# Order of the first two chunks' tiles and of the first FFN operands in a quantised cross-attention and FFN kernel

**Trace summary.** One profiled execution on the slowest core, in us unless ns is written; L12 is line 12 of the kernel. 1 busy time (PEld: TensorE's weight loads), 2 busy tenths in 40 slices (PEclk: granted clock), 3 DMA queues, 4 the chain that ended last, 5 costly groups with the idle time before them and its releaser, 6 DMA issues.

```text
span 661.3 us, 8468 instructions
## 1 busy us (share of the span) xinstructions
PE 643.2 (97%) x3094; PEld 297.7 (45%) x3094; DVE 469.8 (71%) x719; ACT 292.8 (44%) x301; POOL 183.6 (28%) x251
## 2 busy tenths in 40 slices
PE   3998999999999999999999999999999999999998
PEld 3543444444444444444444444444444444444444
DVE  4997467997987886677425589859898998655122
ACT  4774793375812146557535193556561311111000
POOL 2377579012423340011001000002242524123121
PEclk9998999999999999999999999999999999999999
DMA  8999981035277979899857363001546676736103
GB/s 301 402 348 255 288 283 64 1 64 110 41 137 207 248 223 274 210 223 238 263 175 161 95 209 119 0 1 32 111 94 115 160 176 120 184 63 163 61 0 128
DMA packets 157066, 104.90 MB, mean 159 GB/s; under 512 B 133856, under 2 KB 134112, under 8 KB 153312
## 3 DMA queue, kind: packets, MB, share of 16 engines
q1 hardware_dynamic: 156880, 104.35, 60.3%
q10 hardware_dynamic: 144, 0.00, 0.0%
HBM read 54.53 MB, written 16.78 MB: 108 GB/s over the span
## 4 chain that ended last, share of the span: by engine, by line
PE 87%; DVE 5%; DMA 3%; SPq 2%; issue 2%; ACT 0%; DVEq 0%; ACTq 0%
PE Y L938 25%; PE Y L1050 23%; PE corr L1050 21%; PE Y L974 17%; DMA KW<-in_ctx 2%; SPq L373 1%; DVE bn L1124 1%; DVE X L1245 1%; SPq L363 1%; DMA XT<-hl 1%; DVE X L1235 1%; DVE XT L1177 0%; DVE stage L1385 0%; DVE XT L1387 0%; PE corr L955 0%
## 5 line engine op out<-in xcount | busy, mean ns | idle before, releaser
L938 PE MATMUL Y<-A,A1T 128*128 128x512 bf16 x1024 | 225.3, 381 | 4.1 <-DVE X L1245 3.0
L938 PEld LDWEIGHTS Y<-A,A1T 128*128 128x128 bf16 x1024 | 99.9, 98 | 127.2 <-issue 7.0
L974 PE MATMUL Y<-KW,XT 128*128 128x512 fp8e4 x512 | 110.8, 379 | 0.0
L635 POOL TENSOR_TENSOR X<-X,A 128x512 f32<-128x512 f32 x48 | 70.3, 1484 | 134.7 <-DVE A L1459 73.6
L1124 DVE BATCH_NORM_STATS2 bn<-X 128x6 f32<-128x512 f32 x128 | 78.9, 678 | 1.9 <-issue 1.4
L974 PEld LDWEIGHTS Y<-KW,XT 128*128 128x128 f16 x512 | 50.1, 98 | 60.4
L1245 DVE SCALAR_TENSOR_TENSOR X<-Y,par,X 128x512 f32<-128x512 f32 x64 | 46.9, 743 | 28.2 <-PE Y L938 28.1
L1050 PE MATMUL Y<-KW,XT 128*128 128x512 fp8e4 x256 | 56.1, 379 | 0.2 <-DMA XT<-hl 0.2
L721 ACT ACTIVATE A<-cq,par 128x1024 bf16<-128x1024 uint8 x44 | 48.1, 1139 | 17.5 <-PE Y L938 16.9
L716 ACT ACTIVATE cq<-stage,par 128x1024 uint8<-128x1024 f32 x44 | 52.3, 1226 | 6.7 <-DMA stage<-in_ctx 6.6
L591 POOL TENSOR_TENSOR w<-mv,par 128x1 f32<-128x1 f32 x16 | 5.0, 310 | 169.4 <-DVE mv L1128 169.4
(11 more groups left out here) (131 smaller groups left out, 795.2 us busy)
## 6 DMA issues: line engine op xcount, KB each, us to landing
stage<-in_ctx SPq DMA_DIRECT2D x48, 512.0 KB, 5.7
X<-in_x SPq DMA_DIRECT2D x15, 1024.0 KB, 7.2
out<-X SPq DMA_DIRECT2D x14, 1024.0 KB, 4.9
KW<-in_ctx SPq DMA_DIRECT2D x16, 512.0 KB, 9.3
KW<-in_L_ffn_kernel SPq DMA_DIRECT2D x2, 2048.0 KB, 10.3
out<-X SPq DMA_DIRECT2D x3, 512.0 KB, 2.8
X<-in_x SPq DMA_DIRECT2D x2, 512.0 KB, 4.8
A1T<-a SPq DMA_TRANSPOSE x32, 4.1
```

Source lines behind the costliest of these rows:

```text
L635: gt(xs, xs, u_temp[:, j], ALU.add).then_inc(s_added, 1)
L938: last = nc.tensor.matmul(Y[y % 4][:, :], A1T[:, t, m, :], A2[:, C % 2, t, :], start=(t == 0), stop=(t == KT - 1))
L974: last = nc.tensor.matmul(Y[q % 4][:, :], XT[:, m % 2, t // UK, h, t % UK, :], KW[:, t, q * W:(q + 1) * W], start=(t == 0 and h == 0), sto ...
```

**Starting point.**

| what | value |
|---|---|
| median of 3 runs | 663.24 us (663.13 to 663.33) |
| the profiled execution's own time | 663.05 us |
| its span | 661.3 us |
| TensorE (PE) busy | 643.2 us, 97% |
| VectorE (DVE) busy | 469.8 us, 71% |
| ScalarE (ACT) busy | 292.8 us, 44% |
| GpSimd (POOL) busy | 183.6 us, 28% |
| mean granted TensorE clock | 0.997 of full speed |

**Reference program.**

```python
def fake_quant(x, scale, zp):
    q = clip(round(x / scale + zp), 0, 255)
    return (q - zp) * scale
x = x + tanh(g_xattn) * matmul(fake_quant(layernorm(x)), fake_quant(ctx))
n = layernorm(x)
n = concatenate([n[..., :1638], -4 * n[..., 1638:]], axis=-1)
x = x + tanh(g_ffn) * scale * (n @ kernel)
```

**Modification.** It reorders; nothing is computed otherwise. Chunks 0 and 1 are taken in turn for each tile from tile 3 on. VectorE passes the finished groups on (`first_takes`) ahead of the statistics of tiles 6 and 7. One load of ctx is issued before the last tile is turned by DMA. The column sums of chunks 2 and 3 come one group later on TensorE. On ScalarE the high parts of the first two FFN operands stand ahead of the wait for the packed weights and the conversion of T2. On VectorE packing steps 3 and 4 move from ahead of the statistics for the FFN to behind the low part of the second operand.

```diff
--- before.py
+++ after.py
@@ -230,8 +230,8 @@
         LN1_AT = {4: [((8, 0), (8, 1)), ((8, 2), (8, 3)), ((9, 0), (9, 1)), ((9, 2), (9, 3))],
                   5: [((10, 0), (10, 1)), ((10, 2), (10, 3)), ((11, 0), (11, 1)), ((11, 2), (11, 3))],
                   6: [((12, q),) for q in range(NC)], 7: [((13, q),) for q in range(NC)]}
-        first_groups = [(0, 0), (0, 1), (0, 2), (1, 2), (1, 0), (1, 1), (0, 3), (0, 4), (1, 3), (0, 5), (1, 4), (0, 6),
-                        (0, 7), (1, 5), (1, 6), (1, 7)]
+        first_groups = [(0, 0), (0, 1), (0, 2), (1, 2), (1, 0), (1, 1), (0, 3), (1, 3), (0, 4), (1, 4), (0, 5), (1, 5),
+                        (0, 6), (0, 7), (1, 6), (1, 7)]
         PE_TURNS = 3
         flipped = corr[:, 2:4, :].rearrange("p c n -> p (c n)").bitcast(BF16).rearrange("p (t q) -> p t q", q=P)
         ident = a1[:, 0, 0:P]
@@ -406,7 +406,7 @@
                 (load_x if name[0] == "x" else load_ctx)(int(name[1:]))
             for L in range(PE_TURNS, MT):
                 turn_tile(L)
-                for g in {3: (16, 17), 4: (18, 19), 5: (20, 21), 6: (22,), 7: (23,)}[L]:
+                for g in {3: (16, 17), 4: (18, 19), 5: (20, 21), 6: (22, 23), 7: ()}[L]:
                     load_ctx(g)
             for g in range(24, 28):
                 load_ctx(g)
@@ -828,10 +828,10 @@
             center(*range(16, 24))
             scale(*range(24, 28))
             quantized(3)
+            operand_hi(0)
+            operand_hi(1)
             act.wait_ge(t_packed, 5)
             t_convert(0, "T2")
-            operand_hi(0)
-            operand_hi(1)
             t_convert(0, "T1")
             operand_hi(2)
             operand_hi(3)
@@ -1058,7 +1058,7 @@
                         product1(b, c, m)
                         if m == 0 and b * NC + c > NC:
                             column_sums(b * NC + c)
-                        if b == 0 and (c, m) in ((2, 2), (3, 0)):
+                        if b == 0 and (c, m) in ((2, 3), (3, 1)):
                             column_sums(c)
 
                 if b == 0:
@@ -1336,19 +1336,19 @@
             stats_of(5)
             tile_round(4)
             betas(3)
+            first_takes(2, 3)
             stats_of(6)
             betas(4)
             tile_round(5)
-            first_takes(2, 3)
+            first_takes(4, 5)
             stats_of(7)
             betas(5)
             tile_round(6)
-            first_takes(4, 5)
+            first_takes(6)
             betas(6)
             tile_round(7)
-            first_takes(6)
+            first_takes(7)
             betas(7)
-            first_takes(7)
             first_takes(8, 9, 10, 11, 12)
             scale_corr(0)
             scale_corr(1)
@@ -1506,9 +1506,6 @@
             scale_corr(NC - 1)
 
             def first_pair_early(m):
-                if m == 0:
-                    pack_t(0, 3)
-                    pack_t(0, 4)
                 if 1 <= m <= 2:
                     stats2(0, m - 1)
                 if m == 3:
@@ -1517,6 +1514,8 @@
                     operand_lo(0)
                 if m == 5:
                     operand_lo(1)
+                    pack_t(0, 3)
+                    pack_t(0, 4)
                 if m == 6:
                     normalize(0, 1)
```

**Predicted.** TensorE, busy 97% of the span, sets the time; the early gain is spent in the third product's wait: 663.2 + 5.1 (later start) + 1.8 (lowered clock) = 670.1 us, range 667.4 to 672.4.

**Outcome.** The kernel now needs 1.2% more time.

| what | before | after |
|---|---|---|
| median | 663.18 us (662.21 to 663.33, 4 runs) | 671.01 us (670.57 to 671.86, 4 runs) |
| ratio, 95% interval | | 1.0122 (1.011 to 1.0134) |
| profiled execution, its span | 663.05, 661.3 us | 671.86, 670.1 us |

What follows compares the result with a forecast made beforehand.

Steps and rivals of the forecast that it cites:

- That the change loses its time at the third product: Third FFN product on TensorE: operand at 164.0 us, a wait of 8.6 us, 5.1 us later than before.
- That the early gain is spent in that wait: TensorE reaches the FFN about 3.5 us sooner, but whatever was won goes in the wait at the third product.
- The lead of TensorE at the FFN: Start of the FFN: TensorE arrives about 3.5 us sooner, at 141.6 us.
- the short wait that stayed for the turn of tile 3: TensorE early on: the wait ends when tile 3 is turned, at 50.5 us, giving back 1.5 us.
- the clock gave back: The 112 early matmuls on TensorE: 1.8 us at half clock come back if so short a wait doesn't lower the clock.
- That the column sums of chunk 3 hold VectorE at 121 us: VectorE before the FFN: sums still end near 121 us, so it gains 1 us; step 4 ends near 141.9 us.
- What was lost to the clock: TensorE after the wait at the third product: some 1.8 us of lowered clock, as at 52 us.
- The later conversions: ScalarE's conversions after the third operand: they just meet their products, T3 at about 177.6 us.
- The strongest rival: Third operand turned by 155.4 us as ScalarE converts earlier; early gain stays, 659.7 us; chance of faster 0.04.

Runs made afterwards that it cites:

- the early part alone: The changed kernel with the FFN part undone on ScalarE and VectorE; interleaving, earlier passes and later column sums stay: 662.46 us beside 663.08, ratio 0.9992.
- the FFN part alone: The kernel before with only the first two high parts moved ahead on ScalarE and packing steps 3 and 4 moved later on VectorE: 671.85 us, ratio 1.0136.

**Why the prediction was right.**

The main cause of the 7.8 us (663.2 to 671.0 us): TensorE waits 8.9 us for the left operand of the third FFN product, which starts 6.2 us later than before (165.1 for 158.9 us), and then runs 64 matmuls in 16.4 instead of 14.0 us at a lowered clock. The operand is late because its high part stands on ScalarE behind the conversions of T2 and T1, which can start only when VectorE has done packing step 4, now at 143 us instead of 127. ScalarE's part of the change puts two high parts ahead of both conversions, VectorE's part puts the packing behind two low parts. With the two FFN moves undone and the rest kept, the kernel took 662.5 us; with these two moves alone on the kernel before, 671.9 us.

- **That the change loses its time at the third product.** Right. The prediction had 15.4 us of conversions ahead of the high part, the operand turned at 164.0 us and a wait of 8.6 us. The conversions took 15.25 us, the product started at 165.1 and the wait was 8.89 us. With the third and fourth high parts moved between the two conversions this wait was 1.33 us and the kernel took 667.4 us.
- **That the early gain is spent in that wait.** Right, for the most part. The FFN moves with the early part took 671.0 us, without it 671.9 (intervals that overlap), and the wait was 8.9 and 6.7 us. The lead of TensorE at the FFN, forecast as 3.5 us, was 2.9: the short wait that stayed for the turn of tile 3 was 1.65 and not 1.5 us, another of 0.2 us came later, and the clock gave back 1.7 and not 1.8 us.
- **That the column sums of chunk 3 hold VectorE at 121 us.** Right in the time (VectorE's scaling of chunk 3 started at 121.7), wrong in what VectorE gains and incomplete in the cause. The prediction let VectorE gain 1 us; its scaling started 0.3 us sooner (122.02 before), and at packing step 4 nothing was left: it ended at 143.05 and not 141.9 us. That is the 1.1 us by which the operand was later than forecast. Putting these sums one group forward, on the kernel with the early part alone, changed nothing for VectorE and made TensorE wait 3.1 us for GpSimd's running sum (664.6 us). So that sum holds VectorE wherever the column sums stand. The prediction took the time of the column sums as fixed and didn't look at GpSimd at all, whose six adds took 14.26 us before and 18.0 us with the early part.
- **What was lost to the clock.** Also missed in size: the prediction had 1.8 us of lowered clock after the wait, taken from the wait of 3 us at 49 us before; it measured 2.4 us (16.39 less 13.98). With the 1.1 us above this makes 1.7 us over the forecast. The medians show 0.9 (671.0 for 670.1), as the profiled execution was the slowest of four (671.9 us); how the loss divides in the others isn't recorded.
- **The later conversions.** The prediction had T3, the weights of the fifth product, ready at 177.6 us, just in time. They were ready at 178.0, 3.3 us ahead of that product, which came later than forecast by the 1.1 us and by the lowered clock. The margin is real only because of the wait before it: when the wait at the third product was taken away, the fifth waited 3.6 us for T3. This is why moving the third operand forward gave back only 3.6 us (667.4 for 671.0).

The strongest rival, 659.7 us with conversions early enough for the early gain to stay, didn't come about in the change or any variant. Even with all the FFN part as before (662.5 us), most of the early lead was lost again in three waits, 2.2 us in all: two for VectorE's passes and one for the turn of the first FFN operand, behind a VectorE that had stood idle for 2.8 us at the column sums.

The Trainium skill, "PSUM — Partial Sum Buffer", section "Engine vs sequencer instructions", has the queues of ScalarE, VectorE and GpSimd as strict FIFO, first in, first out. The trace agrees for ScalarE: the third operand's high part had its input at 150.4 us and began at 158.25, when the second conversion ended.

**What to carry to other kernels.**

When an instruction is moved ahead of a wait on an in-order engine, count what then stands in one block behind that wait and what comes due during it. Here the first two high parts were made 3.4 us sooner than before, and the third 7.9 us later. Beside the early part the two sooner ones did help: the FFN began at 142.2 us and not at 144.5. The third cost far more. A lead on the bounding engine is worth only as much as the least slack of the engines that must follow it: run each part of a combined change alone, since the costs of parts need not add. Before moving a reduction to spare one engine a wait, ask which engine feeds it, and what that engine runs beside.

**What the runs showed of the hardware.**

**The clock after a wait.** In the changed kernel TensorE stopped at 156.2 us. The columns of these windows are the stretch and its length, TensorE's busy time and count, granted clock, DMA share and GB/s:

```profile
158.00:160.00 2.00, 0.00 (x0) 0.95 0.00 0
160.00:162.00 2.00, 0.00 (x0) 0.50 0.08 17
...
168.00:170.00 2.00, 2.00 (x6) 0.50 1.11 208
170.00:172.00 2.00, 2.00 (x10) 0.99 0.01 1
```

The clock fell to the lower of its two levels (0.50 of full, 1.2 GHz) during the wait and came back to 2.4 GHz near 170 us, after TensorE had been busy again since 165.1. How much a wait cost in the clock didn't follow its length closely. In the profiled executions it was none after waits of 1.3, 1.5 and 1.65 us, 1.7 us after one of 1.96, 1.5 after 3.1 (1.1 in the 112 matmuls and 0.4 in the column sums ahead of them), 1.4 after 3.6, 1.9 after 6.7 and 2.4 after 8.9. Two waits of nearly the same length at the same place differed most: 1.7 us after 2.97 in the kernel before, 2.9 after 2.94 with the FFN part alone (112 matmuls in 26.02 and 27.24 us, for 24.33 at the full clock). The Trainium skill, "TensorE: Matmul & The Clock Gate", section "Part 1: The HAM clock gate (the "warmup" mystery)", says that the default state is throttled and activity releases it; these windows agree, with the lower level reached while TensorE did nothing. The record of the start doesn't: in the kernel before, it shows the full clock as soon as TensorE begins, after 10.7 us without work. But TensorE did 12 matmuls of 128 columns in each microsecond from 11 to 14 us and 22 in the one from 16 us on, so whether it really ran at the full clock there stays open.

**VectorE and GpSimd beside each other.** The six adds of GpSimd on 128x1024 float16 took 14.26 us in the kernel before, the shortest 2.12 us, and 17.99 us in the changed one. The last three there (109.7 to 120.9 us), beside VectorE's packing and its passes, took 2.9, 4.0 and 4.0 us; of the six before, the longest took 2.9. The first packing step began at 109.02 us for 111.55 before, and it took 1.60 us for 2.67. The Trainium skill, "SBUF — State Buffer", section "🔬 SBUF: two separate sides", says that the two engines share one pair of ports as "an exclusive lock, not a bandwidth split", taken among others by a VectorE operation with two SBUF inputs; the longer adds agree with it, but that the packing is what lengthened them is argued and not shown: no run here took it away.
